# First part written out with rows of mean one and centred weights, and GpSimd's second root of a turn placed ahead of its four scatters

## The chip, the cores and the metric

The kernel runs on one core of a Trainium2 chip, as a single launch. The metric is device time in microseconds (us). The kernel before was run three times: 723.29, 719.65 and 718.92 us, a median of 719.65 us. The engines are named as in the profile: PE (TensorE), PEld (its weight loads), DVE (VectorE), ACT (ScalarE), POOL (GpSimd) and SP (SyncE, which issues transfers).

## What is computed

The input is `x`, 128 graphs of 128 nodes with 128 features (float32), and `adj`, 128 adjacency matrices of 128 x 128 (int32). Cut to what matters:

```python
def gnn(feat, adj, W, a_1, a_2, a_12, W_1, W_2):
    h = feat @ W
    logits = (h @ a_1)^T + h @ a_2 + (h @ a_12) @ h^T
    e = where(adj > 0, leaky_relu(logits, 0.2), -9e15)
    h_out = feat @ W_1 + (softmax(e) @ feat) @ W_2
    return elu(h_out)

def ffn(x, W1, b1, Wg, bg, Wd, bd):           # 8 experts
    H = gelu(x @ W1 + b1)                     # 128 -> 512
    probs = softmax(H @ Wg + bg)
    e = argmax(probs)
    return probs[e] * (H @ Wd[e] + bd[e])     # the best expert only

x = x + gnn(layernorm(x), adj, ...)
x = x + ffn(layernorm(x), ...)
```

A layernorm subtracts a row's mean and divides by the square root of its variance plus 1e-5. There are no scale and shift.

## The kernel before

**Two parts.** The first part goes over the 128 graphs in 32 groups of four (`NG`, `TPG`), does the graph layer, the second layernorm, the hidden layer and the gate, and scatters every row of 132 numbers (128 features, probability, token number, mean and reciprocal deviation) to the region of its expert in a DRAM tensor `rows`. The second part reads tiles of 128 rows of one expert back, 136 tiles in 34 groups of four, does hidden layer and expert matrix, and scatters the results to `out` (line 452).

**Turns.** Each engine has its own function `slot`, called once for each turn t. It names the steps in the order in which this engine is to do them, and each step works on group t minus a fixed number (`back(t, by, NG)`). So eight groups are in work at a time, at different stages. A step waits on semaphores that other engines' steps raise (`after`, `hold`, `plain`). Each engine works strictly in the order of its own list. With 32 groups and steps up to seven turns behind, the first part has 39 turns, 0 to 38: turns 0 to 6 have no scatters yet, turns 7 to 38 have four each; a first root is there in turns 0 to 31.

**Written out and looped.** `slots` writes the first 12 turns of the first part out (`PEEL1`), runs the next 20 as five rounds of a hardware loop of four turns, and writes the last 7 out. In the second part 8 turns are written out (`PEEL2`), then come six rounds of four, then the rest. In a loop the numbers waited for are registers, and `hold` adds a tiny instruction on one element (line 245 on POOL, 247 on DVE) that carries the waits.

**What POOL does in a turn.** In this order: `add` (line 402) adds the two halves of elu and the input into `rowb`, for group t-4; `send` (line 425) scatters four tiles of group t-7; `power` for the second layernorm (lines 390 and 392, out to `rowb`, the second root) for group t-4; `power` for the first layernorm (out to `rstd`, the first root) for group t; `number` (lines 411 and 413) writes token numbers.

**What DVE does in a turn.** In this order, in the main: the second normalisation `xn` of group t-5 (line 1008, waits for the second root of the turn before); routing steps; the first normalisation `fn` of group t-1 (line 906, waits for the first root of the turn before); `rr` and `ex` of elu for group t-4 (lines 979 and 981); the softmax division `pr` (line 968); `xT_lo` (line 1019); the copy of `f2` out of PSUM (lines 926 and 927); statistics of the second layernorm (lines 989 and 998, which raise `stats2` for the second root); leaky (line 937); statistics of the first layernorm of group t (lines 887 and 896, which raise `stats`); and the gate's small steps (lines 1033 to 1056).

**Logits.** The term h a_2 of the logits is a vector `vcol`, a 129th column of the product with W_2 (`w2v`), that DVE scales (lines 916, 917) and ACT adds as a bias in four calls of relu, one for each graph (line 752). The term h a_1 comes in as a bias when `gT` is copied (line 726). The mask enters by a product with `far`, one for each graph (line 522).

Of the kernel before, what the change touches and what calls it, by code (L numbers as in the profile page):

```python
# [14 lines left out]
P = 128  # L15
# [27 lines left out]


def back(t, by, n_groups):

    n = t.n - by
    if isinstance(n, int) and not 0 <= n < n_groups:
        return None
    return Group(n, t.ring - by)  # L50


def after(eng, sem, g, ago=0, per=1, last=None):


    n = (g.n - ago + 1) * per
    if isinstance(n, int):
        if n <= 0:
            return
        if last is not None:  # L60
            n = min(n, last * per)
    eng.wait_ge(sem, n)


def build(nc, x, adj, g_w, g_a1, g_a2, g_a12, g_w1, g_w2, f_w1, f_b1, f_wg, f_bg, f_wd, f_bd, rows, out):
# [11 lines left out]
    DEPTH1, PEEL1 = 7, 12  # L77
    DEPTH2, PEEL2 = 4, 8

    ctx = ExitStack()  # L80
    with ctx:
# [51 lines left out]
        mv = sb("mv", [P, 2, TPG, 2])  # L133
        ve = sb("ve", [P, 2, TPG])
# [5 lines left out]
        vcol = sb("vcol", [P, 2, TPG])  # L140
# [67 lines left out]
        def bank(b):  # L208
# [9 lines left out]
        names = ["stats", "var_eps", "rstd_ok", "fn_ok", "fT_ps", "fT_ok", "g_ps", "gT_ok", "f2_ps", "f2_ok", "vcol_ok",  # L218
                 "lg_ps", "relu_ok", "mask_ok", "leaky_ok", "nmax_ok", "probs", "rsum_ok", "probs_n", "pT_ps", "pT_ok",
                 "hout_ps", "expm", "elu_neg", "elu_pos", "x2_ok", "bn_ok", "bn2_ok",  # L220
# [14 lines left out]
        def hold(eng, *waits):  # L235


            waits = [w for w in waits if w]
            for s, n in waits:
                eng.wait_ge(s, n)  # L240
            if any(not isinstance(n, int) for _, n in waits):
                one = spare[:, used_spare[0]:used_spare[0] + 1]
                used_spare[0] += 1
                if eng.engine == mybir.EngineType.Pool:
                    nc.gpsimd.tensor_tensor(one, half[0:1, 0:1], half[0:1, 0:1], ALU.add)  # L245
                else:
                    nc.vector.memset(one, 0.0)
# [5 lines left out]
        def of(sem_, g, ago=0, per=1):  # L253

            n = (g.n - ago + 1) * per
            return None if isinstance(n, int) and n <= 0 else (sem_, n)

        def landed(sem_, g, per, ago=0):


            if isinstance(g.n, int):
                n = ((g.n - g.two) // 2 + 1 - ago // 2) * 16 * per
                return (sem_, n) if n > 0 else None
            return (sem_, (g.n + (2 - g.two - ago)) * (8 * per))
# [23 lines left out]
        def _(sp):  # L288
            def load_weights(n):

                if n == 0:
                    for dst, src in ((w_sb[:], g_w), (a12_sb[:], g_a12), (a_sb[:, 0:1], g_a1), (a_sb[:, 1:2], g_a2),
                                     (w2v[:, 0:C], g_w2), (bg[0:1, :], f_bg.rearrange("(o e) -> o e", o=1))):
                        sp.dma_start(dst, src, allow_slow_non_contiguous=True).then_inc(gat_loaded, 16)
                if n == 1:
                    sp.wait_ge(consts, 23)
                    for dst, src in ((w1g[:], g_w1), (w1f[:], f_w1), (b1f[:], f_b1.rearrange("(h p) -> p h", p=P)),
# [8 lines left out]
            def load(t):  # L306
# [5 lines left out]
                if not isinstance(g.n, int):  # L312
                    sp.dma_start(xb[:, g.ring], x_g[bass.ds(g.n, 1)].rearrange("o n t c -> (o n) t c")
                                 ).then_inc(x_in[g.ring], 16)
                elif g.n != 3:
                    sp.dma_start(xb[:, g.ring], x_g[g.n]).then_inc(x_in[g.ring], 16)
                if isinstance(g.n, int) and g.n == 0:
                    load_weights(0)
                if isinstance(g.n, int) and g.n == 2:
                    sp.dma_start(xb[:, 3], x_g[3]).then_inc(x_in[3], 16)  # L320
                after(sp, S["mask_ok"], g, 2)
                sp.dma_start(adjb[:, g.two], adj_g[g.n] if isinstance(g.n, int) else
                             adj_g[bass.ds(g.n, 1)].rearrange("o n t c -> (o n) t c")).then_inc(adj_in[g.two], 16)
                if isinstance(g.n, int) and g.n > 0:
                    load_weights(g.n)

            slots(sp, load, NG, 0, PEEL1)
# [4 lines left out]
            def load_rows(t):  # L332
# [5 lines left out]
                for b in range(TPG // 2 if isinstance(q.n, int) and q.n < 2 else TPG):  # L338
# [3 lines left out]
            slots(sp, load_rows, NQ, 0, PEEL2)  # L342
# [4 lines left out]
        def _(pool):  # L347
# [8 lines left out]
            nc.gpsimd.memset(half[:], -0.5).then_inc(consts, 1)  # L356
            nc.gpsimd.memset(upto[:], 1.0).then_inc(consts, 1)
# [7 lines left out]
            pool.wait_ge(consts, 13)  # L365
# [16 lines left out]
            pool.wait_ge(consts, 23)  # L382
# [55 lines left out]
            slots(pool, slot, NG, DEPTH1, PEEL1)  # L438
# [19 lines left out]
            slots(pool, send_out, NQ, DEPTH2, PEEL2)  # L458

        @block.tensor  # L460
        def _(pe):

            pe.wait_ge(ident_ok, 2)
            pe.wait_ge(gat_loaded, 16 * 6)
            nc.tensor.transpose(ps[:, 0, 0:P], w_sb[:], ident[:])
            nc.tensor.transpose(ps[:, 0, P:2 * P], a12_sb[:], ident[:]).then_inc(setup_pe, 1)
            pe.wait_ge(consts, 23)
            pe.wait_ge(setup_dve, 2)
            nc.tensor.matmul(ps[:, 1, 0:C], a12T[:], wT[:], start=True, stop=True)
            nc.tensor.matmul(ps[:, 1, 256:258], wT[:], a_sb[:], start=True, stop=True)  # L470
            nc.tensor.matmul(ps[:, 1, 320:320 + NE], ones_row[:], bg[0:1, :], start=True, stop=True).then_inc(setup_pe, 1)
            pe.wait_ge(setup_dve, 6)
            nc.tensor.matmul(ps[:, 2, 0:C], wT[:], a12wT[:], start=True, stop=True).then_inc(setup_pe, 1)
            pe.wait_ge(setup_dve, 7)
# [21 lines left out]
            def t_f2(t):  # L496
# [5 lines left out]
                if not (isinstance(n, int) and n <= 0):  # L502
                    pe.wait_ge(S["hid_ok"], n)
                after(pe, S["pos_ok"], g, 5)
                after(pe, S["carried"], g, 5)
# [744 lines left out]
```

## Time and profile before

| what | value |
|---|---|
| median of 3 runs | 719.65 us (718.92 to 723.29) |
| profiled execution, its own time | 722.0 us |
| its span | 720.2 us |
| granted TensorE clock, mean | 0.962 |
| PE busy | 620.5 us (86%) |
| DVE busy | 516.1 us (72%) |
| ACT busy | 462.9 us (64%) |
| POOL busy | 451.1 us (63%) |
| chain that ended last | PE 35%, POOL 23%, issue 22%, DVE 9% |
| first part | from the start to about 460 us |
| second part | from about 460 us to the end |

The profile is of one execution, and its times are from the span's start. Busy shares are averages over the two parts. The chain that ended last is followed back from the last instruction; "issue" in it is time in which an engine waited for nothing that the profile shows.

### The profile page before, as it was taken

The numbers are of one execution on the slowest core, as the hardware profiler recorded it, in microseconds if no ns is written. First come the engines' busy times: TensorE is split into PE (matmuls) and PEld (weight loads), VectorE is DVE, ScalarE is ACT, GpSimd is POOL, SyncE is SP. The second block draws the span as 40 slices with busy tenths as digits, with TensorE's granted clock in tenths as the row PEclk, the third lists the DMA queues.
The fourth block names the chain that finished last, engine by engine and source line by source line (L and its number), as shares of the span: only waits on it lengthen the run. The fifth ranks groups of instructions, "written<-read, shape, count | busy, mean of one in ns | idle before, by whom it ended". The sixth has DMA issues, their size and how long they took to land.

```text
span 720.2 us, 18264 instructions
## 1 busy us (share of the span) xinstructions
PE 620.5 (86%) x4458; PEld 510.0 (71%) x4459; DVE 516.1 (72%) x2173; ACT 462.9 (64%) x972; POOL 451.1 (63%) x692
## 2 busy tenths in 40 slices
PE   3789989898898898898898885089999999999994
PEld 2667777676676677676676653079889898998993
DVE  4689999888889889889789853445656555565651
ACT  1569989898897888888788974054444444444540
POOL 5134777777777777777777664406555565655566
PEclk9999999999999999999999997589999999999998
DMA  5522121211211212112111000313232222323220
GB/s 136 159 62 67 54 78 57 75 57 49 77 55 53 72 52 69 59 48 77 55 44 52 25 27 24 91 28 84 72 82 69 79 78 68 81 70 80 71 64 29
DMA packets 66302, 47.33 MB, mean 66 GB/s; under 512 B 9143, under 2 KB 60855, under 8 KB 66258
## 3 DMA queue, kind: packets, MB, share of 16 engines
q1 hardware_dynamic: 56626, 29.15, 15.1%
q0 software_dynamic: 8480, 17.13, 7.4%
q10 hardware_dynamic: 1152, 0.54, 0.3%
q8 instruction: 19, 0.31, 0.2%
q14 instruction: 25, 0.20, 0.1%
HBM read 29.13 MB, written 18.17 MB: 66 GB/s over the span
## 4 chain that ended last, share of the span: by engine, by line
PE 35%; POOL 23%; issue 22%; DVE 9%; ACT 1%; POOLq 1%; DMA 1%; SPq 0%; DVEq 0%; ACTq 0%
PE ps L693 15%; POOL rows L425 12%; PE ps L570 6%; PE ps L572 5%; PE ps L571 5%; POOL rowb L392 3%; DVE fn L906 2%; PE ps L662 2%; POOL rstd L392 2%; DVE xn L1008 2%; POOL ve L390 2%; POOL spare L245 2%; POOL out L452 1%; DVE pr L968 1%; DVE ex L981 1%
## 5 line engine op out<-in xcount | busy, mean ns | idle before, releaser
L452 POOL DMA_INDIRECT out<-xb,desti x136 | 133.4, 981 | 50.0 <-issue 49.7
L425 POOL DMA_INDIRECT rows<-rowb,desti x128 | 132.1, 1032 | 43.8 <-issue 35.9
L841 ACT ACTIVATE hT<-ps,b1f 128x512 f32<-128x512 f32 x136 | 89.9, 691 | 88.6 <-PE ps L572 88.2
L693 PE MATMUL ps<-wd,hT 128*128 x1088 | 126.9, 275 | 0.0
L693 PEld LDWEIGHTS ps<-wd,hT 128*128 128x128 f32 x1088 | 124.2, 192 | 0.1
L570 PE MATMUL ps<-xT_hi,w_hi 128*128 128x512 f32 x264 | 116.2, 440 | 8.4 <-ACT xT_hi L781 2.9
L572 PE MATMUL ps<-xT_lo,w_hi 128*128 128x512 f32 x264 | 107.3, 406 | 0.0
L571 PE MATMUL ps<-xT_hi,w_lo 128*128 128x512 f32 x264 | 107.0, 405 | 0.0
L1215 DVE SCALAR_TENSOR_TENSOR xb<-ps,rowb,xb 128x128 f32<-128x128 f32 x136 | 38.3, 344 | 73.5 <-PE ps L693 73.5
L402 POOL TENSOR_TENSOR rowb<-ex,rr 128x512 f32<-128x512 f32 x32 | 46.3, 1447 | 69.6 <-DVE ex L981 40.7
L790 ACT ACTIVATE hT<-ps,b1f 128x512 f32<-128x512 f32 x128 | 82.4, 690 | 3.8 <-PE ps L572 3.3
L570 PEld LDWEIGHTS ps<-xT_hi,w_hi 128*128 128x128 f32 x264 | 51.2, 194 | 25.9 <-issue 8.9
L572 PEld LDWEIGHTS ps<-xT_lo,w_hi 128*128 128x128 f32 x264 | 51.3, 194 | 12.4
L1008 DVE TENSOR_SCALAR xn<-rowb 128x128 f32<-128x128 f32 x128 | 35.6, 341 | 33.2 <-POOL rowb L392 33.2
L752 ACT ACTIVATE relu<-ps,vcol 128x128 f32<-128x128 f32 x128 | 36.6, 368 | 33.9 <-PE ps L523 33.5
L832 ACT CAST xT_hi<-ps 128x512 fp32r<-128x512 f32 x34 | 19.9, 586 | 58.3 <-PE ps L662 58.3
L571 PEld LDWEIGHTS ps<-xT_hi,w_lo 128*128 128x128 f32 x264 | 51.6, 196 | 8.0 <-issue 0.2
L549 PE MATMUL ps<-w1g,fT 128*128 128x128 f32 x256 | 50.1, 278 | 0.0
L550 PE MATMUL ps<-f,pT 128*128 128x128 f32 x256 | 50.0, 277 | 0.0
L764 ACT ACTIVATE pr<-lg,nmax 128x128 f32<-128x128 f32 x128 | 49.4, 390 | 0.0
L449 POOL TENSOR_TENSOR turn<-half 1x1 f32<-1x1 f32 x34 | 6.8, 199 | 67.6 <-DVE xb L1215 67.6
L523 PE MATMUL ps<-fT,gT 128*128 128x128 f32 x256 | 46.5, 303 | 0.0
(152 smaller groups left out, 1445.8 us busy)
## 6 DMA issues: line engine op xcount, KB each, us to landing
rowb<-rows SPq DMA_DIRECT2D x132, 66.0 KB
xb<-x SPq DMA_DIRECT2D x32, 256.0 KB, 2.9
adjb<-adj SPq DMA_DIRECT2D x32, 256.0 KB, 3.3
out<-xb,desti POOLq DMA_INDIRECT x136, 2.3
rows<-rowb,desti POOLq DMA_INDIRECT x128, 2.3
bd_all<-L_ffn_bd SPq DMA_DIRECT2D x1, 512.0 KB, 5.9
rows<-padrow ACTq DMA_DIRECT2D x4, 66.0 KB, 2.0
rows<-padrow SPq DMA_DIRECT2D x4, 66.0 KB, 1.8
```

The source lines that it names most:

```text
L425: nc.gpsimd.indirect_dma_start(rows[:, :], bass.IndirectOffsetOnAxis(desti[:, g.ring, b:b + 1], 0), rowb[:, g.ring, b, :], None, bounds_ch ...
L452: nc.gpsimd.indirect_dma_start(out_rows[:, :], bass.IndirectOffsetOnAxis(ctok[:, q.ring, b:b + 1], 0), cout[:, q.ring, b, :], None, bounds ...
L549: nc.tensor.matmul(bank(B_H)[:, b, :], fT[:, g.ring, b * P:(b + 1) * P], w1g[:], start=True, stop=False)
L550: m = nc.tensor.matmul(bank(B_H)[:, b, :], pT[:, g.two, b * P:(b + 1) * P], f2[:, g.ring, b, :], start=False, stop=True)
L570: nc.tensor.matmul(acc, w_hi, hi, start=True, stop=False)
L571: nc.tensor.matmul(acc, w_lo, hi, start=False, stop=False)
L572: return nc.tensor.matmul(acc, w_hi, lo, start=False, stop=True)
L693: m = nc.tensor.matmul(bank(B_Y + q.two)[:, b, :], chT[:, q.two, h, b * P:(b + 1) * P], wd[:, bass.ds(w * (NCH * C) + h * C, C)], start=(h ...
L764: nc.scalar.activation(pr[:, g.two, b, :], lg[:, g.two, b, :], ACT.Exp, bias=nmax[:, g.two, b:b + 1], accum_out=psumr[:, g.two, b:b + 1]). ...
L790: nc.scalar.activation(hT[:, g.two, h, :], ps[:, HID_BANK[h], :], ACT.Gelu, bias=b1f[:, h:h + 1]).then_inc(S["hid_ok"], 1)
L841: nc.scalar.activation(chT[:, q.two, h, :], ps[:, C_HID + h, :], ACT.Gelu, bias=b1f[:, h:h + 1]).then_inc(C_["hid"], 1)
L1008: m = V.tensor_scalar(xn2[:, g.two, b, :], rowb[:, g.ring, b, 0:C], rowb[:, g.ring, b, MEAN:MEAN + 1], rowb[:, g.ring, b, RSTD:RSTD + 1], ...
```

## The change

There are four edits.

1. **All turns are written out.** `slots` has no loop left, in either part, and with it the one-element instructions of `hold` go.
2. **Rows of mean one.** POOL works out std = (variance + eps) times its reciprocal root and below = mean - std (the new `shift`, behind the first root), and DVE normalises with (x - below) * rstd, which is the layernorm plus one. W, W_1 and W_2 are centred at the start, so that the ones carry the terms of a_1 and a_2 inside the one product `pair`, and a -1 inside h_out. `vcol`, `uv` and `w2v` go; relu is one instruction, the product with `far` is one, and `f2` fits one bank and is copied at once.
3. **The sum of elu moves.** POOL's `add` goes. DVE's second step of elu goes too, and a new DVE step `d_x2` forms min(ex, 1) + rr straight into `rowb`.
4. **POOL's order.** The second root now stands ahead of the four scatters.

```diff
-def slots(eng, emit, n_groups, depth, peeled):
-    looped = (n_groups - peeled) // RING * RING
-    for t in range(peeled):
-        emit(Group(t, t))
-    with eng.Fori(peeled // RING, (peeled + looped) // RING) as k:
-        for j in range(RING):
-            emit(Group(k * RING + j, j))
-    for t in range(peeled + looped, n_groups + depth):
-        emit(Group(t, t))
+def slots(emit, n_groups, depth):
+    for t in range(n_groups + depth):
+        emit(t)
...
         def hold(eng, *waits):
-            waits = [w for w in waits if w]
-            for s, n in waits:
-                eng.wait_ge(s, n)
-            if any(not isinstance(n, int) for _, n in waits):
-                one = spare[:, used_spare[0]:used_spare[0] + 1]
-                ...
-                    nc.gpsimd.tensor_tensor(one, half[0:1, 0:1], half[0:1, 0:1], ALU.add)
+            for wait in waits:
+                plain(eng, wait)
...
-            def add(t):
-                g = back(t, 4, NG)
-                ...
-                after(pool, S["elu_pos"], g)
-                after(pool, S["elu_neg"], g)
-                plain(pool, landed(sent[g.two], g, TPG, RING))
-                nc.gpsimd.tensor_tensor(rowb[:, g.ring, :, 0:C], ex[:, g.two], rr[:, g.two],
-                                        ALU.add).then_inc(S["x2_ok"], 1)
+            def shift(t):
+                g = back(t, 0, NG)
+                ...
+                hold(pool, of(S["rstd_ok"], g))
+                nc.gpsimd.tensor_tensor(std[:, g.two], ve[:, g.two], rstd[:, g.two], ALU.mult).then_inc(S["std_ok"], 1)
+                hold(pool, of(S["std_ok"], g))
+                nc.gpsimd.tensor_tensor(below[:, g.two], mv[:, g.two, :, 0], std[:, g.two],
+                                        ALU.subtract).then_inc(S["below_ok"], 1)
...
             def slot(t):
-                add(t)
-                send(t, range(TPG))
                 power(t, 4, "stats2", "var_eps2", ve2, lambda g: rowb[:, g.ring, :, RSTD],
                       lambda g: rowb[:, g.ring, :, RSTD], "rstd2_ok", "xn_ok")
+                send(t, range(TPG))
                 power(t, 0, "stats", "var_eps", ve, lambda g: mv[:, g.two, :, 1],
                       lambda g: rstd[:, g.two], "rstd_ok", "fn_ok")
+                shift(t)
                 number(t)
...
-                for b in range(TPG):
-                    nc.tensor.matmul(bank(B_L)[:, b, :], far[:], maskb[:, g.two, b, :], start=True, stop=False)
+                nc.tensor.matmul(ps[:, B_L, :], far[:], maskb[:, g.two].rearrange("p t c -> p (t c)"), start=True, stop=False)
+                for b in range(TPG):
...
-                for b in range(TPG):
-                    m = nc.scalar.activation(relu[:, g.two, b, :], bank(B_L)[:, b, :], ACT.Relu,
-                                             bias=vcol[:, g.two, b:b + 1], scale=1.0 - SLOPE)
-                m.then_inc(S["relu_ok"], 1)
+                nc.scalar.activation(relu[:, g.two], bank(B_L), ACT.Relu,
+                                     scale=1.0 - SLOPE).then_inc(S["relu_ok"], 1)
...
                 dve.wait_ge(setup_pe, 1)
-                V.tensor_copy(wT[:], ps[:, 0, 0:P]).then_inc(setup_dve, 1)
+                dve.wait_ge(consts, 24)
+                V.tensor_reduce(wmean[:], ps[:, 0, 0:P], AX.X, ALU.add).then_inc(setup_dve, 1)
                 V.tensor_copy(a12T[:], ps[:, 0, P:2 * P]).then_inc(setup_dve, 1)
+                V.tensor_scalar(center[:], ident[:], -1.0 / C, None, ALU.add).then_inc(setup_dve, 1)
+                dve.wait_ge(setup_dve, 3)
+                V.tensor_scalar(wmean[:], wmean[:], 1.0 / C, None, ALU.mult).then_inc(setup_dve, 1)
+                dve.wait_ge(setup_dve, 4)
+                V.tensor_scalar(wT[:], ps[:, 0, 0:P], wmean[:], None, ALU.subtract).then_inc(setup_dve, 1)
+                V.tensor_scalar(a1_all[:], ones_f[:], a_sb[:, 0:1], 1.0 / C, ALU.mult, ALU.mult)
+                V.tensor_scalar(a2_all[:], ones_f[:], a_sb[:, 1:2], 1.0 / C, ALU.mult, ALU.mult)
...
-                after(dve, S["rstd_ok"], g)
+                after(dve, S["below_ok"], g)
...
-                    m = V.tensor_scalar(fn[:, g.two, b, :], xb[:, g.ring, b, :], mv[:, g.two, b, 0:1],
+                    m = V.tensor_scalar(fn[:, g.two, b, :], xb[:, g.ring, b, :], below[:, g.two, b:b + 1],
                                         rstd[:, g.two, b:b + 1], ALU.subtract, ALU.mult)
...
-                V.scalar_tensor_tensor(rr[:, g.two], bank(B_H), 0.0, xb[:, g.ring], ALU.max,
+                V.scalar_tensor_tensor(rr[:, g.two], bank(B_H), -1.0, xb[:, g.ring], ALU.max,
                                        ALU.add).then_inc(S["elu_pos"], 1)
-                V.tensor_scalar(ex[:, g.two], ex[:, g.two], 1.0, -1.0, ALU.min, ALU.add).then_inc(S["elu_neg"], 1)
+            def d_x2(t):
+                g = back(t, 4, NG)
+                ...
+                plain(dve, landed(sent[g.two], g, TPG, RING))
+                after(dve, S["elu_pos"], g)
+                V.scalar_tensor_tensor(rowb[:, g.ring, :, 0:C], ex[:, g.two], 1.0, rr[:, g.two], ALU.min,
+                                       ALU.add).then_inc(S["x2_ok"], 1)
...
                 d_route(t, 3)
+                d_x2(t)
                 d_probs(t)
-                d_v(t)
                 d_probs_n(t)
```

**POOL, one written-out turn of the first part, before.** In brackets are the semaphores that an instruction waits for.

```order
L402 TENSOR_TENSOR rowb<-ex,rr 128x4x128 [waits sent0,elu_neg,elu_pos]
L425 DMA rows<-rowb,desti 132224x132 [waits tok_ok,rstd2_ok,sent1,prob_ok,desti_ok]
L425 DMA rows<-rowb,desti 132224x132 x3
L390 TENSOR_SCALAR ve<-rowb 128x4 [waits stats2]
L392 TENSOR_TENSOR rowb<-ve,half 128x4 [waits xn_ok,var_eps2]
L390 TENSOR_SCALAR ve<-mv 128x4 [waits stats]
L392 TENSOR_TENSOR rstd<-ve,half 128x4 [waits fn_ok,var_eps]
L411 CAST rowb<-tok 128x4 [waits tok_next,x2_ok]
L413 TENSOR_SCALAR tok<-tok 128x4 [waits tok_ok]
```

The same turn of the changed kernel:

```order
L359 TENSOR_SCALAR ve<-rowb 128x4 [waits stats2]
L361 TENSOR_TENSOR rowb<-ve,half 128x4 [waits xn_ok,var_eps2]
L394 DMA rows<-rowb,desti 132224x132 [waits tok_ok,rstd2_ok,sent0,prob_ok,desti_ok]
L394 DMA rows<-rowb,desti 132224x132 x3
L359 TENSOR_SCALAR ve<-mv 128x4 [waits stats]
L361 TENSOR_TENSOR rstd<-ve,half 128x4 [waits fn_ok,var_eps]
L369 TENSOR_TENSOR std<-ve,rstd 128x4 [waits rstd_ok]
L371 TENSOR_TENSOR below<-mv,std 128x4 [waits std_ok]
L380 CAST rowb<-tok 128x4 [waits tok_next,x2_ok]
L382 TENSOR_SCALAR tok<-tok 128x4 [waits tok_ok]
```

The add is gone, the wait for `stats2` is now the first thing in the turn, with the scatters behind it, and two small steps stand between the first root and the token numbers.

**DVE, from the first normalisation to the softmax division, before, written out:**

```order
L906 TENSOR_SCALAR fn<-xb,mv,rstd 128x128 [waits fT_ps,rstd_ok]
L906 TENSOR_SCALAR fn<-xb,mv,rstd 128x128 x3
L1087 TENSOR_REDUCE dest<-pos 128x4 [waits pos_hot]
L1069 RECIPROCAL rowb<-gs 128x4 [waits gs_ok]
L979 SCALAR_TENSOR_TENSOR rr<-ps,xb 128x512 [waits expm,x2_ok,hout_ps]
L981 TENSOR_SCALAR ex<-ex 128x512
L1090 CAST desti<-dest 128x4 [waits dest_ok]
L961 RECIPROCAL rsum<-psumr 128x4 [waits probs]
L916 TENSOR_SCALAR vcol<-ps 128x3 [waits relu_ok,f2_ps]
L917 TENSOR_SCALAR vcol<-ps 128x1
L968 TENSOR_TENSOR pr<-pr,rsum 128x512 [waits rsum_ok]
```

The same stretch of the changed kernel:

```order
L873 TENSOR_SCALAR fn<-xb,below,rstd 128x128 [waits fT_ps,below_ok]
L873 TENSOR_SCALAR fn<-xb,below,rstd 128x128 x3
L1051 TENSOR_REDUCE dest<-pos 128x4 [waits pos_hot]
L1033 RECIPROCAL rowb<-gs 128x4 [waits gs_ok]
L935 SCALAR_TENSOR_TENSOR rr<-ps,xb 128x512 [waits expm,x2_ok,hout_ps]
L1054 CAST desti<-dest 128x4 [waits dest_ok]
L944 SCALAR_TENSOR_TENSOR rowb<-ex,rr 128x4x128 [waits elu_pos,sent0]
L917 RECIPROCAL rsum<-psumr 128x4 [waits probs]
L924 TENSOR_TENSOR pr<-pr,rsum 128x512 [waits rsum_ok]
```

The first normalisation waits for `below_ok` where it waited for `rstd_ok`; the sum into `rowb` is DVE's, and waits for the scatters (`sent0`) that last used its buffer.

## Rows read from the trace of the kernel before

**Rows 1.** Timeline of POOL, written-out turns: start, duration, engine, line, out<-in, count, idle before.

```profile
103.61 1.26 POOL L402 TENSOR_TENSOR rowb<-ex,rr 128x512 f32<-128x512 f32 x1 [1.91 <-DVE rr L979]
105.05 1.36 POOL L425 DMA_INDIRECT rows<-rowb,desti  x1 [0.17 <-issue]
...
109.26 0.97 POOL L425 DMA_INDIRECT rows<-rowb,desti  x1 [0.30 <-issue]
...
112.23 1.04 POOL L392 TENSOR_TENSOR rstd<-ve,half 128x4 f32<-128x4 f32 x1
113.23 0.19 POOL L411 CAST rowb<-tok 128x4 int32<-128x4 f32 x1
113.51 0.32 POOL L413 TENSOR_SCALAR tok<-tok 128x4 f32<-128x4 f32 x1
```

**Rows 2.** Timeline of DVE, the turn after it.

```profile
113.40 1.11 DVE L906 TENSOR_SCALAR fn<-xb,mv,rstd 128x128 f32<-128x128 f32 x4
...
114.61 0.65 DVE L979 SCALAR_TENSOR_TENSOR rr<-ps,xb 128x512 f32<-128x512 f32 x1
115.19 0.41 DVE L981 TENSOR_SCALAR ex<-ex 128x512 f32<-128x512 f32 x1
...
115.80 1.76 DVE L968 TENSOR_TENSOR pr<-pr,rsum 128x512 f32<-128x512 f32 x1
...
118.08 0.54 DVE L926 COPY f<-ps 128x384 f32<-128x384 f32 x1
...
120.11 0.37 DVE L998 BATCH_NORM_AGGREGATE rowb<-bn 128x2 f32<-128x6 f32 x4
```

**Rows 3.** Timeline of POOL: starts of the add in turns 7, 12, 32 and 35.

```profile
66.91 1.29 POOL L402 TENSOR_TENSOR rowb<-ex,rr 128x512 f32<-128x512 f32 x1 [3.65 <-DVE ex L981]
...
128.09 1.78 POOL L402 TENSOR_TENSOR rowb<-ex,rr 128x512 f32<-128x512 f32 x1 [2.06 <-DVE ex L981]
...
390.98 1.26 POOL L402 TENSOR_TENSOR rowb<-ex,rr 128x512 f32<-128x512 f32 x1 [1.63 <-DVE rr L979]
...
424.67 1.27 POOL L402 TENSOR_TENSOR rowb<-ex,rr 128x512 f32<-128x512 f32 x1 [3.13 <-DVE rr L979]
```

**Rows 4.** Groups by line of POOL in two looped turns (180 to 206.7).

```profile
L245 POOL TENSOR_TENSOR spare<-half 1x1 f32<-1x1 f32 x14 | 3.3, 232 | 0.8 <-POOL ve L390 0.5
```

**Rows 5.** Timeline of DVE, a looped turn.

```profile
206.78 0.69 DVE L968 TENSOR_TENSOR pr<-pr,rsum 128x512 f32<-128x512 f32 x1
```

**Rows 6.** Timeline of POOL in turn 5, where it waits for the second layernorm's statistics.

```profile
48.30 0.23 POOL L390 TENSOR_SCALAR ve<-rowb 128x4 f32<-128x4 f32 x1 [1.87 <-DVE rowb L998]
48.61 1.04 POOL L392 TENSOR_TENSOR rowb<-ve,half 128x4 f32<-128x4 f32 x1
```

**Rows 7.** Last line of the view of line 425's instructions.

```profile
DMA to landing us min/median/max: 2.3/2.3/4.0
```

**Rows 8.** Stretches: busy us of each engine, then granted PE clock, DMA share, GB/s.

```profile
244.00:248.00 4.00, 2.39 (x21) 1.98 (x20) 4.00 (x13) 2.14 (x7) 2.20 (x5) 1.00 0.28 84
248.00:252.00 4.00, 4.00 (x12) 2.61 (x12) 3.47 (x17) 3.14 (x4) 3.09 (x4) 0.62 0.26 81
128.00:377.00 249.00, 219.76 (x1671) 170.56 (x1670) 213.22 (x1004) 210.28 (x476) 190.16 (x342) 0.99 0.20 61
```

**Rows 9.** Chain of waits, second part: start, duration, what (32 expert products of a turn).

```profile
480.07 3.57 PE ps L693 x32
...
507.36 3.57 PE ps L693 x32
514.68 3.57 PE ps L693 x32
...
689.11 3.57 PE ps L693 x32
```

**Rows 10.** Timeline of ACT, the four relus of a turn.

```profile
116.43 1.14 ACT L752 ACTIVATE relu<-ps,vcol 128x128 f32<-128x128 f32 x4 [0.46 <-PE ps L523]
```

**Rows 11.** Timeline of DVE, the last step of the weights' preparation.

```profile
9.81 0.29 DVE L864 COPY pair<-ps 128x128 f32<-128x128 f32 x1 [0.88 <-PE ps L473]
```

More of the change, by code:

```diff
@@ L133, in build @@
         mv = sb("mv", [P, 2, TPG, 2])
+        std = sb("std", [P, 2, TPG])
+        below = sb("below", [P, 2, TPG])
         ve = sb("ve", [P, 2, TPG])
@@ L255, in of @@
             n = (g.n - ago + 1) * per
-            return None if isinstance(n, int) and n <= 0 else (sem_, n)
+            return (sem_, n) if n > 0 else None
         def landed(sem_, g, per, ago=0):
[L261 to L264, printed above, removed]
+            n = ((g.n - g.two) // 2 + 1 - ago // 2) * 16 * per
+            return (sem_, n) if n > 0 else None
         block = ctx.enter_context(nc.Block())
@@ L311, in load @@
                 after(sp, S["elu_pos"], g, RING)
[L312 to L315, printed above, removed]
+                if g.n != 3:
                     sp.dma_start(xb[:, g.ring], x_g[g.n]).then_inc(x_in[g.ring], 16)
-                if isinstance(g.n, int) and g.n == 0:
+                if g.n == 0:
                     load_weights(0)
-                if isinstance(g.n, int) and g.n == 2:
+                if g.n == 2:
                     sp.dma_start(xb[:, 3], x_g[3]).then_inc(x_in[3], 16)
                 after(sp, S["mask_ok"], g, 2)
-                sp.dma_start(adjb[:, g.two], adj_g[g.n] if isinstance(g.n, int) else
-                             adj_g[bass.ds(g.n, 1)].rearrange("o n t c -> (o n) t c")).then_inc(adj_in[g.two], 16)
-                if isinstance(g.n, int) and g.n > 0:
+                sp.dma_start(adjb[:, g.two], adj_g[g.n]).then_inc(adj_in[g.two], 16)
+                if g.n > 0:
                     load_weights(g.n)
-            slots(sp, load, NG, 0, PEEL1)
+            slots(load, NG, 0)
             pad(sp, range(0, NE, 2))
@@ L336, in load_rows @@
                 after(sp, C_["out"], q, RING)
-                for b in range(TPG // 2 if isinstance(q.n, int) and q.n < 2 else TPG):
+                for b in range(TPG // 2 if q.n < 2 else TPG):
                     r = sp.value_load(row_tab[0:1, bass.ds(q.n * TPG + b, 1)], min_val=0, max_val=NE * REGION)
                     sp.dma_start(crow[:, q.ring, b, :], rows[bass.ds(r, P), :]).then_inc(rows_in[q.ring], 16)
-            slots(sp, load_rows, NQ, 0, PEEL2)
+            slots(load_rows, NQ, 0)
             for i in range(2):
@@ L501, in t_f2 @@
                 n = (g.n - 4) * NCH + 3
-                if not (isinstance(n, int) and n <= 0):
+                if n > 0:
                     pe.wait_ge(S["hid_ok"], n)
-                after(pe, S["pos_ok"], g, 5)
-                after(pe, S["carried"], g, 5)
                 for b in range(TPG):
-                    m = nc.tensor.matmul(ps_f2[:, b, :] if b < F2_IN else ps_f2b[:, 0, :],
-                                         fT[:, g.ring, b * P:(b + 1) * P], w2v[:], start=True, stop=True)
+                    m = nc.tensor.matmul(bank(B_F2)[:, b, :], fT[:, g.ring, b * P:(b + 1) * P], w2g[:],
+                                         start=True, stop=True)
                 m.then_inc(S["f2_ps"], 1)
@@ L577, in t_hid @@
                     return
-                if isinstance(g.n, int) and g.n == 0:
+                if g.n == 0:
                     pe.wait_ge(w1_parts, 2)
@@ L585, in t_hid @@
                     n = g.n * NCH + (0, -2, -2, 1)[h]
-                    if not (isinstance(n, int) and n <= 0):
+                    if n > 0:
                         pe.wait_ge(S["hid_ok"], n)
@@ L623, in t_rank @@
                 after(pe, S["carried"], g, 1)
-                after(pe, S["f2_ok"], g, -4, last=NG)
                 for b in range(TPG):
@@ L671, in c_hid @@
                 n = q.n * NCH + h - (NCH - 1)
-                if not (isinstance(n, int) and n <= 0):
+                if n > 0:
                     pe.wait_ge(C_["hid"], n)
@@ L725, in a_gT @@
                 after(act, S["lg_ps"], g, 2)
-                nc.scalar.activation(gT[:, g.two], ps[:, B_G, :], ACT.Identity, bias=uv[:, 0:1]).then_inc(S["gT_ok"], 1)
+                nc.scalar.copy(gT[:, g.two], ps[:, B_G, :]).then_inc(S["gT_ok"], 1)
             def a_pT(t):
@@ L772, in a_expm @@
                 after(act, S["x2_ok"], g, 2)
-                nc.scalar.activation(ex[:, g.two], bank(B_H), ACT.Exp).then_inc(S["expm"], 1)
+                nc.scalar.activation(ex[:, g.two], bank(B_H), ACT.Exp, bias=1.0).then_inc(S["expm"], 1)
             def a_xT(t):
@@ L1092, in slot @@
             def slot(t):
-                filling = isinstance(t.n, int) and t.n < RING
+                filling = t < RING
                 if filling:
```

138 lines of the change are left out of this document (55 added, 83 removed).

## The prediction

> **What bounds the kernel now.** I read the two halves apart, since the page's shares mix them. In the second part PE is never idle: the chain of waits is a row of expert products, one block each turn [rows 9]. In the first part no engine is full. The long stretch of looped turns, 128 to 377 [rows 8], holds 19 turns, so each has 249/19 = 13.1 us, of which ACT works 11.1, DVE 11.2, PE 11.6 (its durations overlap) and POOL 10.0. A turn that is longer than all of these is a ring of waits. The POOL timeline [rows 1] shows it: POOL sits idle 1.91 us until DVE's elu, adds (1.26), and sends four scatters at once, from 104.87 to 110.23, 5.36 us. Behind them come both roots, and DVE's normalisations wait for these [rows 2]. So the ring is: elu on DVE, add, scatters, two roots, normalisations, elu. It takes (128.09 - 66.91)/5 = 12.2 us in written-out turns and (390.98 - 128.09)/20 = 13.1 us in looped ones [rows 3]. The difference is the one-element instructions, 7 a turn of 0.23 us on POOL [rows 4], less what they hide.
>
> **The ring after the change.** The reader should put two facts of the order side by side. POOL's turn t now begins with the wait for `stats2` of turn t, and the scatters and the first root stand behind it. On DVE, `stats2` of turn t is raised after `fn` of turn t, and `fn` of turn t+1 waits for POOL's first root and `shift` of turn t. That closes a new ring: DVE from `fn` to `stats2`, then all of POOL's turn, then `fn` again. Nothing in it overlaps. Before, `stats2` was long there when POOL reached the second root, since the scatters went first; only elu, early in DVE's turn, was in the ring.
>
> DVE's half. From the start of `fn` to the end of the second aggregate it is 113.40 to 120.48, 7.08 us [rows 2]. Off this: the division `pr` took 1.76 us here, beside the add on POOL, and takes 0.69 where it doesn't meet the add in this way [rows 5], so -1.07 now that POOL has no add. The second elu step, 0.33 from start to start; the two `vcol` steps, about 0.12; the second copy of `f2`, about 0.08. Added: the sum into `rowb`, which no row shows. It lies between the elu step on 512 elements (0.41) and the one that reads PSUM (0.65) [rows 2]; I take 0.62, near the latter, which is the same instruction with two operands, with its wait for `rr`. That gives 7.08 - 1.07 - 0.33 - 0.12 - 0.08 + 0.62 = 6.1 us.
>
> POOL's half. Where POOL waited for this aggregate already, the second root began 0.31 us after its first step and took 1.04 [rows 6]; with 0.08 for the signal that is 1.43. The scatters with their gap: 5.36 [rows 1]. The first root: 0.31 + 1.04, with a start a little late, 1.4. `shift` is two steps on 128x4, each waiting for the one before. The nearest rows are the cast and the step behind it, 0.28 from start to start [rows 1], and 0.23 for a sum of one element [rows 4]; the far bound is the root, also a step of two operands on 128x4, at 1.04. I take 0.28 each, 0.56 in all (at the far bound 2.1), since a product and a difference are nearer to the sum. Together 1.43 + 5.36 + 1.4 + 0.56 = 8.8 us.
>
> So a turn is 6.1 + 8.8 = **14.9 us**. The ring holds from `fn` of turn 7 to `fn` of turn 32, 25 turns: 372.5 us. Before, the same 25 turns took 390.98 - 66.91 = 324.1 us [rows 3]. **+48.4 us**. The written-out turns are in this sum: without the new ring, the loop's 0.9 us in 20 turns would be a gain of 18.
>
> **The other terms.**
> - Second part written out. 30 turns from 480.07 to 689.11 take 209.0 us; a written-out one takes (507.36 - 480.07)/4 = 6.82, but the first past a loop's edge 7.32 [rows 9]. 30 x 6.82 = 204.6: **-4.4 us**. Here rows and rule can differ on whether code that is twice as long runs as well; the written-out stretch shows no stall. The Trainium skill (Runtime: NRT & Kernel Launch, Instruction fetch mechanics) says that instructions are fetched ahead in sequence and that a taken branch can stall; the edge of 0.5 us agrees with it.
> - Preparing the weights, one chain to `pair` at 9.81 [rows 11]. It gains a reduce, two waits for short steps, three copies' worth of DVE work (0.2 to 0.3 each), one more load ahead (0.45) and four products on PE (about 0.4 each): +2.8. All filling turns stand behind it.
> - ACT's relu: four calls took 1.14 [rows 10]; one call on 512 elements should take about 0.69. In the filling turns 2 to 6 ACT is on the way: up to -2.2. Later the ring hides it. With the line above: **+1 us** (bounds 0 and +3).
> - The joined product with `far`, the shorter waits of f2, the second step of elu: inside turns where PE and ACT have spare time; nothing, as the ring has 2.7 us more than a written-out turn that held all their work.
> - Turns 33 to 35. There is no `fn` to wait for, but the sum into `rowb` must wait until the scatters of the turn before have landed: the last starts 1.43 + 0.17 + 4.2 = 5.8 us after the aggregate and lands 2.3 later [rows 7]. From there to the next aggregate are 4.3, 3.7 and 2.4 us of DVE's steps. So these turns take about 12.5, 12 and 10.6, 35 us, against 33.7 from 390.98 to 424.67 [rows 3]. Against that, the last second root is there 1.4 us after its statistics and not behind scatters. Net **-2 us** (bounds -6 and +1).
>
> Sum on the profiled execution: 722.0 + 48.4 - 4.4 + 1 - 2 = 765.0 us. That execution is 2.35 us above the median of 719.65, so I forecast **763 us**, 6% slower.
>
> **The rivals.**
> *TensorE at half clock becomes the bound (slower still).* In the new turn PE waits about 1.9 us for `fn` and 1.5 for the division, close together. In the trace such a pair of waits (busy 2.39 of 4 us, clock 1.00) stood right before a stretch with the clock at 0.62, that is partly at 1.2 GHz [rows 8]. The Trainium skill (TensorE: Matmul & The Clock Gate, Part 1) says that the clock falls to half after an idle window and comes back after a busy one; by it nearly every new turn would hold a slow stretch. A slow stretch of about 4 us costs 2 us of PE's work, and the turn has 2.7 us to spare, so I hold it hidden. If it lasted 8 us, 4 us less 2.7 would show: 1.3 x 25 = +33, **796 us**. Against it: PE that is slow is also idle less. Chance 0.09.
>
> *The new ring doesn't bind (faster).* If POOL's stretch from `stats2` to `below` fitted into what DVE does between the aggregate and the next `fn` (5.2 us in rows 2 and the turn after), the turn would be ACT's or DVE's: ACT 11.1 less 0.45. With 11 us: 25 x 11 = 275, -49, and with the small terms **668 us**. This decides once POOL's 8.8 us were under about 5; the scatters alone are 5.36. For it speaks only that they might be quicker while DVE is idle: the waits of 0.30 between them and 0.97 each hardly moved in any turn [rows 1]. Chance 0.04.
>
> *The ring is there but shorter, with a turn as before (no change).* It takes 13.1 us: both halves would have to be 0.9 us shorter each, for instance the scatters at 1.0 us each without gaps and DVE's half at 5.3. Then 722.0 - 4.4 + 1 - 2 = 716.6, or **714 us** on the median. Chance 0.04, and 0.02 for what lies between it and the forecast's range.
>
> *The edit does not do what it says.* The order that stands in the sections above shows each step in its place, so I give this nothing.
>
> **How the numbers follow.** The forecast has 0.81. Its own range: a turn between 14.3 and 15.7 us (DVE's half 5.8 to 6.5, scatters 5.2 to 5.6, `shift` 0.45 to 1.0) is -15 to +20, the small terms -6 to +5; both ends at once are unlikely, so 746 to 785. To hold 8 in 10 with the part of the clock rival that is near, I widen to **745 to 792**. A difference of under 1% (7 us) is about what runs of this kernel, which spread by 0.6%, can't tell from none. Chances: faster 0.04, within 1% 0.04, slower 0.92.
>
> **What the profile after would show.** Right: POOL idle 5 to 6 us each turn ahead of its second root's first step, released by DVE's aggregate; DVE idle 3 us or more ahead of `fn`, released by POOL's `below`; no wait ahead of `xn`; the first of the four scatters within 0.2 us of the second root; starts of the second root 14.9 us apart; `pr` at 0.7 us in every turn; expert products 6.82 us apart throughout. Wrong: POOL waiting little, or a turn that ends on ACT; scatters that shrink; a granted clock in turns 7 to 32 under 0.8 with `fn` no longer waiting; `shift` steps near 1 us each.

## The result and the profile after

The changed kernel takes **762.56 us** (761.56 to 765.38, 4 runs), against 719.81 us for the kernel before in its 4 runs. The ratio is 1.059, with a 95% interval of 1.0553 to 1.0628: 6% slower. The forecast was 763 us. The profiled execution took 765.38 us, with a span of 763.6 us.

The page of the changed kernel, its busy rows and the chain that ended last (busy us, share of the span, instructions):

```profile
PE 632.8 (83%) x4338; PEld 519.2 (68%) x4368; DVE 505.1 (66%) x2041; ACT 445.2 (58%) x876; POOL 383.9 (50%) x585
...
PEclk9999998899998999998999989958999999999998
...
issue 39%; PE 31%; POOL 24%; DVE 2%; POOLq 1%; DMA 1%; ACT 1%; SPq 1%; DVEq 0%; ACTq 0%
...
L359 POOL TENSOR_SCALAR ve<-rowb 128x4 f32<-128x4 f32 x32 | 7.1, 222 | 193.8 <-DVE rowb L962 193.8
...
L873 DVE TENSOR_SCALAR fn<-xb,below,rstd 128x128 f32<-128x128 f32 x128 | 35.6, 342 | 69.2 <-POOL below L371 69.1
```

DVE, ACT and POOL are all busy for less time than before, POOL by 67 us, and the kernel is slower. The last two rows hold the cause: POOL now sits idle 193.8 us ahead of the first step of the second root, until DVE's aggregate, and DVE sits idle 69.2 us ahead of `fn`, until POOL's `below`. Each waits for the other.

POOL's timeline for one turn (start, duration, instruction, idle before), the counterpart of [rows 1]:

```profile
221.67 0.22 POOL L359 TENSOR_SCALAR ve<-rowb 128x4 f32<-128x4 f32 x1 [5.99 <-DVE rowb L962]
221.97 1.04 POOL L361 TENSOR_TENSOR rowb<-ve,half 128x4 f32<-128x4 f32 x1
223.19 1.10 POOL L394 DMA_INDIRECT rows<-rowb,desti  x1 [0.18 <-issue]
...
227.14 0.97 POOL L394 DMA_INDIRECT rows<-rowb,desti  x1 [0.30 <-issue]
228.13 0.24 POOL L359 TENSOR_SCALAR ve<-mv 128x4 f32<-128x4 f32 x1
228.46 1.04 POOL L361 TENSOR_TENSOR rstd<-ve,half 128x4 f32<-128x4 f32 x1
...
229.86 0.20 POOL L371 TENSOR_TENSOR below<-mv,std 128x4 f32<-128x4 f32 x1
```

And DVE's, the turn before and the start of the next, the counterpart of [rows 2]:

```profile
215.25 1.11 DVE L873 TENSOR_SCALAR fn<-xb,below,rstd 128x128 f32<-128x128 f32 x4 [2.00 <-POOL below L371]
...
216.46 0.66 DVE L935 SCALAR_TENSOR_TENSOR rr<-ps,xb 128x512 f32<-128x512 f32 x1
...
217.22 0.69 DVE L944 SCALAR_TENSOR_TENSOR rowb<-ex,rr 128x512 f32<-128x512 f32 x1
...
218.04 0.69 DVE L924 TENSOR_TENSOR pr<-pr,rsum 128x512 f32<-128x512 f32 x1
...
221.22 0.37 DVE L962 BATCH_NORM_AGGREGATE rowb<-bn 128x2 f32<-128x6 f32 x4
...
230.09 1.12 DVE L873 TENSOR_SCALAR fn<-xb,below,rstd 128x128 f32<-128x128 f32 x4 [3.51 <-POOL below L371]
```

Read them as one ring. `fn` starts at 215.25, the aggregate ends at 221.59: 6.34 us on DVE. POOL begins 0.08 later, and `fn` starts at 230.09: 8.50 us on POOL. Nothing overlaps, and the turn is 14.84 us.

### The profile page after: what moved, and what is told of

Same layout as the page of the kernel before. It is cut to its first block, busy times and chain, and to the rows that moved or that the text cites. A ratio compares the mean times of both kernels' runs of the same rounds, so it can differ in the third digit from the quotient of the medians.

```text
span 763.6 us, 16712 instructions
## 1 busy us (share of the span) xinstructions
PE 632.8 (83%) x4338; PEld 519.2 (68%) x4368; DVE 505.1 (66%) x2041; ACT 445.2 (58%) x876; POOL 383.9 (50%) x585
## 4 chain that ended last, share of the span: by engine, by line
issue 39%; PE 31%; POOL 24%; DVE 2%; POOLq 1%; DMA 1%; ACT 1%; SPq 1%; DVEq 0%; ACTq 0%
PE ps L658 15%; POOL rows L394 14%; PE ps L536 4%; PE ps L538 4%; PE ps L537 4%; POOL rstd L361 4%; PE ps L627 2%; POOL ve L359 2%; POOL out L421 1%; POOL tok L382 1%; POOL below L371 1%; POOL std L369 1%; POOL rowb L361 1%; POOL rowb L380 1%; PE ps L466 0%
## 5 line engine op out<-in xcount | busy, mean ns | idle before, releaser
L536 PE MATMUL ps<-xT_hi,w_hi 128*128 128x512 f32 x264 | 121.6, 461 | 7.4 <-issue 2.0
L537 PE MATMUL ps<-xT_hi,w_lo 128*128 128x512 f32 x264 | 111.9, 424 | 0.0
L538 PE MATMUL ps<-xT_lo,w_hi 128*128 128x512 f32 x264 | 111.6, 423 | 0.0
L359 POOL TENSOR_SCALAR ve<-rowb 128x4 f32<-128x4 f32 x32 | 7.1, 222 | 193.8 <-DVE rowb L962 193.8
L873 DVE TENSOR_SCALAR fn<-xb,below,rstd 128x128 f32<-128x128 f32 x128 | 35.6, 342 | 69.2 <-POOL below L371 69.1
L536 PEld LDWEIGHTS ps<-xT_hi,w_hi 128*128 128x128 f32 x264 | 54.1, 205 | 22.4 <-issue 6.0
L538 PEld LDWEIGHTS ps<-xT_lo,w_hi 128*128 128x128 f32 x264 | 54.3, 206 | 13.8
L456 PE MATMUL ps<-ident,fn 128*128 128x128 f32 x128 | 22.4, 303 | 48.0 <-DVE fn L873 47.4
L537 PEld LDWEIGHTS ps<-xT_hi,w_lo 128*128 128x128 f32 x264 | 54.4, 206 | 8.5 <-issue 0.2
L456 PEld LDWEIGHTS ps<-ident,fn 128*128 128x128 f32 x128 | 15.2, 153 | 52.5 <-DVE fn L873 48.5
```

Source lines behind the costliest of these rows:

```text
L536: nc.tensor.matmul(acc, w_hi, hi, start=True, stop=False)
L537: nc.tensor.matmul(acc, w_lo, hi, start=False, stop=False)
L538: return nc.tensor.matmul(acc, w_hi, lo, start=False, stop=True)
```

## The experiments

Nine kernels were run, each beside runs of the kernel before on the same chip (medians of 720.57 to 722.12 us), so ratios are given.

**The scatters first again.** In the changed kernel, POOL's order alone is put back:

```diff
             def slot(t):
+                send(t, range(TPG))
                 power(t, 4, "stats2", ...)
-                send(t, range(TPG))
                 power(t, 0, "stats", ...)
                 shift(t)
                 number(t)
```

> The changed kernel with POOL's turn in the old order: scatters, second root, first root, shift, token numbers. Theory (ring through the wait for stats2 with the scatters behind it): the scatters then start at the route step, 2 us after fn, and overlap DVE's half; the ring is 2.0 + 5.4 + 1.4 + 1.4 + 0.6 = 10.8 us, near ACT's own 10.6, so a turn of about 11.2 us and 763 - 25 x 3.65 = 672 us. Rival (the time went to DVE's extra step, or to TensorE at half clock): 763 us, within 10.

Measured: 669.28 us, ratio 0.9293 (0.9278 to 0.9309). POOL's timeline:

```profile
201.70 1.10 POOL L394 DMA_INDIRECT rows<-rowb,desti  x1 [2.38 <-DVE desti L1054]
...
212.95 1.11 POOL L394 DMA_INDIRECT rows<-rowb,desti  x1 [2.37 <-DVE desti L1054]
```

The turn is 11.25 us, and the first scatter goes as soon as the routing step has its targets, well before the aggregate. So edit 4 by itself costs 93 us, and the other three together gain 51.

**The order of the roots in the kernel before.** The kernel before, with only its POOL order changed:

```diff
             def slot(t):
                 add(t)
-                send(t, range(TPG))
                 power(t, 4, "stats2", ...)
+                send(t, range(TPG))
                 power(t, 0, "stats", ...)
                 number(t)
```

> The kernel before with nothing changed but POOL's order: add, second root, scatters, first root, token numbers. Theory: the same ring closes, DVE 6.5 to 7.1, root 1.6, scatters 5.4, first root 1.9 with its one-element instructions, so a turn of 15.0 to 15.8 us against 13.1: 720 + 25 x 2.5 = 782 us (770 to 795). Rival (the centred rows and the new DVE step made the loss): 720 us, within 7.

Measured: 780.6 us, ratio 1.0833 (1.0815 to 1.0851). The two waits, from the timelines of POOL and DVE:

```profile
225.59 0.18 POOL L245 TENSOR_TENSOR spare<-half 1x1 f32<-1x1 f32 x1 [3.56 <-DVE rowb L998]
```

```profile
218.41 1.13 DVE L906 TENSOR_SCALAR fn<-xb,mv,rstd 128x128 f32<-128x128 f32 x4 [4.36 <-POOL rstd L392]
```

The first of the two is the one-element instruction that carries the wait for `stats2` in a looped turn. From turn 12 on, turns of about 14.8 and 16.2 us mostly alternate, 15.45 on average over 25 turns, and why they differ was not found out. The same pair of waits is there without any of the other edits. The ring belongs to the order, and centred rows and DVE's new step are not needed for it.

**Both roots first, and two scatters on either side.** In the changed kernel:

```diff
# both roots first
                 power(t, 4, "stats2", ...)
-                send(t, range(TPG))
                 power(t, 0, "stats", ...)
                 shift(t)
+                send(t, range(TPG))
                 number(t)
...
# two and two
                 power(t, 4, "stats2", ...)
-                send(t, range(TPG))
+                send(t, (0, 1))
                 power(t, 0, "stats", ...)
                 shift(t)
+                send(t, (2, 3))
                 number(t)
```

> The changed kernel with both roots and shift ahead of the scatters. Theory: the scatters leave the ring, which becomes DVE's own turn of about 10 us or ACT's of 10.6; a turn of about 11 us, 668 us. If the wait for stats2 itself were the price, whatever stands behind it, it stays near 763 us.

> The changed kernel with two of the four scatters behind shift: second root, two scatters, first root, shift, two scatters, token numbers. Theory: what stands between the wait for stats2 and below counts one for one, so a turn is 14.85 - 2 x 1.27 = 12.3 us and the time 763 - 25 x 2.54 = 699 us. If something else held the turn (clock, ACT), the gain is smaller than half of that.

Measured: 817.37 us, ratio 1.1371 (1.1313 to 1.1429), and 789.05 us, ratio 1.0956 (1.0907 to 1.1005). Both forecasts failed, and on the wrong side. With both roots first, DVE's timeline shows the sum into `rowb` in two turns that follow each other, and POOL's the last scatter between them:

```profile
202.96 0.69 DVE L944 SCALAR_TENSOR_TENSOR rowb<-ex,rr 128x512 f32<-128x512 f32 x1 [4.53 <-DMA rows<-rowb,desti]
...
220.14 0.69 DVE L944 SCALAR_TENSOR_TENSOR rowb<-ex,rr 128x512 f32<-128x512 f32 x1 [4.58 <-DMA rows<-rowb,desti]
```

```profile
216.94 0.98 POOL L394 DMA_INDIRECT rows<-rowb,desti  x1 [0.30 <-issue]
```

The wait is for a transfer. `rowb` has four buffers: group n uses the one that group n-4 had, and group n-4 is scattered one turn before the sum of group n is formed. Scatters put late in a turn land in the middle of the next one, 3.2 us after the start of the last at 216.94, and DVE stands still ahead of the sum, with `pr`, the aggregate and all that follows behind it. That is a second ring, of 17.2 us. (1.6 us of it are POOL's wait for the statistics of the first layernorm, which DVE forms late here because it waits as long for TensorE's gate product.) I had named this very wait for turns 33 to 35, and left it out here.

With two scatters on either side the same wait takes the place of the first ring. Of the waits of this run (total us, times, longest us, between 100 and 430) the largest on DVE is

```profile
DVE rowb L945 <- DMA rows<-rowb,desti: 65.0, 20, 5.7
```

and `fn` waits for `below` for 5.4 us in all, against 61.5 us in the changed kernel between 90 and 430. The turn is 15.95 us on average. How much of it the buffer costs is not shown, since more buffers were given only to the run with both roots first.

**The same with eight buffers.** To tell that apart from a price of the wait for `stats2` itself, the run with both roots first was given eight buffers of `rowb` and `desti` in the first part:

```diff
-        rowb = sb("rowb", [P, RING, TPG, ROW])
+        rowb = sb("rowb", [P, 8, TPG, ROW])
...
-        desti = sb("desti", [P, RING, TPG], I32)
+        desti = sb("desti", [P, 8, TPG], I32)
...
-                plain(dve, landed(sent[g.two], g, TPG, RING))
+                plain(dve, landed(sent[g.two], g, TPG, 8))
...
```

> The run with both roots ahead of the scatters (it took 817 us), with 8 buffers in place of 4 for rowb and desti in the first part. Theory now: there the sum into rowb on DVE waited 4.5 us a turn for the scatters of the turn before to land, since they used the same buffer; with 8 buffers that wait goes, a turn is 11 to 11.5 us and the time 665 to 680 us. If the wait for stats2 at the head of POOL's turn cost by itself, it stays over 740 us.

Measured: **665.55 us**, ratio 0.9214 (0.9198 to 0.9229), the fastest kernel of this study. POOL's timeline:

```profile
204.84 0.22 POOL L359 TENSOR_SCALAR ve<-rowb 128x4 f32<-128x4 f32 x1 [1.12 <-DVE rowb L962]
...
216.09 0.22 POOL L359 TENSOR_SCALAR ve<-rowb 128x4 f32<-128x4 f32 x1 [1.57 <-DVE rowb L962]
```

POOL still begins its turn with the wait for the aggregate, yet the turn is 11.25 us. The wait by itself costs nothing. What costs is work that someone else needs behind it: the scatters between it and the first root in the changed kernel, the scatters' landing in the run with both roots first.

**Without shift.** DVE subtracts the mean itself and waits for the first root. This kernel leaves out the terms that the ones carry, and it is there for its time alone:

```diff
-                shift(t)
...
-                after(dve, S["below_ok"], g)
+                after(dve, S["rstd_ok"], g)
...
-                    m = V.tensor_scalar(fn[:, g.two, b, :], xb[:, g.ring, b, :], below[:, g.two, b:b + 1],
+                    m = V.tensor_scalar(fn[:, g.two, b, :], xb[:, g.ring, b, :], mv[:, g.two, b, 0:1],
```

> The changed kernel without shift: DVE subtracts the mean itself and waits for the first root, so rows have mean zero and the products of the graph layer lack the terms that the ones carry. Theory: the two steps stand in the ring one for one, 0.55 us in 25 turns: 763 - 14 = 749 us. If they were hidden: 763 us, within 4.

Measured: 748.92 us, ratio 1.0372 (1.0344 to 1.04). POOL's timeline:

```profile
213.09 0.22 POOL L359 TENSOR_SCALAR ve<-rowb 128x4 f32<-128x4 f32 x1 [5.98 <-DVE rowb L961]
...
227.39 0.22 POOL L359 TENSOR_SCALAR ve<-rowb 128x4 f32<-128x4 f32 x1 [5.98 <-DVE rowb L961]
```

A turn of 14.30 us, 0.55 less than 14.85. Two steps of 0.20 us each with their signals count in full, 25 times: the ring adds up one for one.

**TensorE kept busy.** In the changed kernel, TensorE gets products that nobody reads where it would idle:

```diff
...
                 t_lg(t)
+                t_warm(t, 28)
                 t_fT(t)
+                t_warm(t, 14)
                 t_pT(t)
```

> The changed kernel with products that nobody reads on TensorE in turns 8 to 31, 28 ahead of the transposes of fn and 14 behind them, 128 columns each, so that it does not idle there. Theory: the granted clock of the first part rises from 0.91 to 0.97 or more and the time stays at 763 us within 4, since the slow stretches lie beside the wait of DVE for below. Rival (the half clock is part of the loss): 10 us or more are gained.

Measured: 761.4 us, ratio 1.054 (1.0522 to 1.0557), against 1.059 (1.0553 to 1.0628) for the changed kernel. The same stretch of both, first the changed kernel, then this one (busy us of PE, PEld, DVE, ACT, POOL, then the granted clock):

```profile
90.00:320.00 230.00, 190.31 (x1323) 147.08 (x1337) 169.23 (x744) 164.82 (x346) 115.96 (x190) 0.92 0.18 54
```

```profile
90.00:320.00 230.00, 210.95 (x1983) 172.17 (x1982) 168.52 (x737) 161.50 (x344) 114.68 (x189) 1.00 0.18 55
```

The clock goes from 0.92 to 1.00, and the time stays, with turns of 14.85 us. The slow stretches of the changed kernel are real and are not on the path.

**The kernel before, written out.** Edit 1 alone: `slots` emits every turn, in both parts.

```diff
-    for t in range(peeled):
-        emit(Group(t, t))
-    with eng.Fori(peeled // RING, (peeled + looped) // RING) as k:
-        ...
-    for t in range(peeled + looped, n_groups + depth):
+    for t in range(n_groups + depth):
         emit(Group(t, t))
```

> The kernel before with every turn of both parts written out and nothing else changed. Theory: 20 looped turns of 13.1 us become 12.2 (-18) and the second part loses its loop edges (-4): 720 - 22 = 698 us. If code that is twice as long had to be waited for, the gain would be under 10 us.

Measured: 697.32 us, ratio 0.9662 (0.9646 to 0.9678). The gain is 25 us against the 722.12 us of the kernel before on the same chip. The longer code was not waited for.

**The sum of elu back on POOL.** The run with the scatters first, with edit 3 undone:

```diff
             def slot(t):
+                add(t)
                 send(t, range(TPG))
...
+                V.tensor_scalar(ex[:, g.two], ex[:, g.two], 1.0, None, ALU.min).then_inc(S["elu_neg"], 1)
...
-                d_x2(t)
```

> The changed kernel with POOL's old order and the sum of elu back on POOL at the head of its turn (DVE keeps min(ex, 1) as a step of its own). It differs from the run with the scatters first (669 us) in edit 3 alone. Theory: the sum stands ahead of the scatters in the ring, 1.3 us plus its meeting with the softmax division on the port that the two engines share: a turn of 12.4 to 12.8 us against 11.25, 669 + 25 x 1.35 = 703 us. If ACT bounded the turn anyway, it is 669 us, within 5.

Measured: 708.21 us, ratio 0.9823 (0.9779 to 0.9867). POOL's and DVE's timelines:

```profile
207.77 1.26 POOL L369 TENSOR_TENSOR rowb<-ex,rr 128x512 f32<-128x512 f32 x1 [1.85 <-DVE ex L947]
...
220.29 1.28 POOL L369 TENSOR_TENSOR rowb<-ex,rr 128x512 f32<-128x512 f32 x1 [1.86 <-DVE ex L947]
```

```profile
207.88 1.70 DVE L934 TENSOR_TENSOR pr<-pr,rsum 128x512 f32<-128x512 f32 x1
```

A turn of 12.52 us here and 12.65 on average over 25, and `pr`, which starts while the sum is under way on POOL, takes 1.70 us again. So the steps from the kernel before are, by ratios of 720 us: edit 1, -24; edit 2 with POOL's sum left, +12 (696 to 707); edit 3, -38 (707 to 669); edit 4, +93. Edit 2's price lies in the turns. POOL's second root of turns 7 and 32, in the kernel before written out and then in this one:

```profile
74.97 0.55 POOL L385 TENSOR_SCALAR ve<-rowb 128x4 f32<-128x4 f32 x1
...
379.12 0.47 POOL L385 TENSOR_SCALAR ve<-rowb 128x4 f32<-128x4 f32 x1
```

```profile
73.91 0.78 POOL L359 TENSOR_SCALAR ve<-rowb 128x4 f32<-128x4 f32 x1
...
390.14 0.47 POOL L359 TENSOR_SCALAR ve<-rowb 128x4 f32<-128x4 f32 x1
```

The 25 turns take 304.2 and 316.2 us, 0.48 a turn more, close to the 0.55 that `shift` took in the run without it. The longer preparation of the weights doesn't show, as turn 7 comes no later. That it is `shift` alone was not run apart.

## Why the prediction was right

**The new ring was the forecast, and is what is there.** Turns 7 and 32 by POOL's second root, and turn 35:

```profile
72.61 0.22 POOL L359 TENSOR_SCALAR ve<-rowb 128x4 f32<-128x4 f32 x1 [7.13 <-DVE rowb L962]
...
445.11 0.22 POOL L359 TENSOR_SCALAR ve<-rowb 128x4 f32<-128x4 f32 x1 [5.99 <-DVE rowb L962]
...
479.67 0.22 POOL L359 TENSOR_SCALAR ve<-rowb 128x4 f32<-128x4 f32 x1 [3.52 <-DVE rowb L962]
```

25 turns in 372.5 us, 14.9 us each, the forecast to the tenth; against the 324.1 of [rows 3] that is +48.4. The two halves were each off by a little, in opposite directions, so this closeness is partly luck:
- DVE's half was put at 6.1 and is 6.34. The sum into `rowb` adds 0.72, not 0.62: it takes 0.69, as the step that reads PSUM does, and first waits for `rr`. And the two `vcol` steps had been free before, since they filled the wait for the reciprocal; I had counted 0.12 for them. The division at 0.69 us was right.
- POOL's half was put at 8.8 and is 8.50. The first scatter takes 1.10 in place of the 1.36 of [rows 1], now that no sum on 512 elements stands ahead of it; with the gap ahead of them the four take 5.10, just under the 5.2 to 5.6 that the prediction allowed. `shift` took 0.56, as put: the cast's row was the right neighbour, and the far bound, the root's 1.04 each, was far off.

**The other terms.** In the second part the expert products begin (chain of waits):

```profile
527.57 3.57 PE ps L658 x32
...
732.33 3.57 PE ps L658 x32
```

That is 204.8 us for 30 turns against the 209.0 of [rows 9], -4.3 for a forecast of -4.4. The last step of the weights' preparation starts at 12.80 us (DVE's timeline) against the 9.81 of [rows 11], +3.0 for +2.8:

```profile
12.80 0.29 DVE L834 COPY pair<-ps 128x128 f32<-128x128 f32 x1 [1.74 <-PE ps L445]
```

Of these, 1.7 us are left at `fn` of turn 7, where the forecast was +1. The other 1.3 were made up in the filling turns, by the prediction's account through ACT's shorter relu (0.60 us for one call); no run took that apart. Turns 33 to 35 took 34.6 us (445.11 to 479.67) for 35, against 33.7. The last scatter starts 67.7 us after `fn` of turn 32 where it was 70.4: -2.7 for -2. The sum of the terms is 48.4 + 1.7 - 2.7 - 4.3 = 43.1, and the spans differ by 43.4.

**The rivals.** Half the clock as the bound: the slow stretches came nearly as that rival said, a clock of 0.57 over one 4 us stretch, and of 0.50, the level of 1.2 GHz throughout, over another, but the slack held them, as the run with the busy TensorE shows. PE was busy for 0.71 us of the 4 us ahead of the first (clock 1.00), and for 1.40 us of the 4 us ahead of the second (clock 0.99). That fits the rule that the prediction cited from the Trainium skill (TensorE: Matmul & The Clock Gate, Part 1). The stretches:

```profile
200.00:204.00 4.00, 0.71 (x5) 0.50 (x6) 3.56 (x12) 0.98 (x2) 0.64 (x4) 1.00 0.10 30
204.00:208.00 4.00, 4.00 (x11) 2.81 (x12) 3.47 (x15) 2.33 (x3) 1.12 (x2) 0.57 0.34 102
...
220.00:224.00 4.00, 4.00 (x21) 3.02 (x20) 3.95 (x23) 3.60 (x7) 2.07 (x3) 1.00 0.09 26
...
232.00:236.00 4.00, 3.46 (x12) 2.79 (x13) 3.94 (x11) 1.17 (x2) 0.00 (x0) 0.50 0.44 131
```

A slow stretch only eats into DVE's wait: after the one at 204, `fn` waited 2.00 us for `below`, after the stretch at full clock at 220 it waited 3.51, and both turns are about 14.85 us long. The slack that the prediction put at 2.7 us was thus 3.5, and in the turns between 90 and 440 it was never used up: the shortest of these waits is 1.37 us. The prediction's sign of "3 us or more" ahead of `fn` came only in the turns without a slow stretch; the mean is 2.7. The faster rival, in which the ring doesn't bind, gave 668 us, worked out on the profiled execution; less the 2.35 us that the forecast takes off, it is 665. That is near what the kernel does as soon as the ring is opened (669 and 666 us), so its price was about right and its condition was not met.

**What failed** are two expectations behind the prediction, the ones for both roots first and for two and two. The step that failed is the same in both: I took the scatters out of the ring that I knew, and then its remainder or the largest load of an engine as the next limit, without walking through the waits on buffers that the moved scatters would release later.

What limits the turn of 11.25 us in the two fastest kernels was not settled by a run. The rows point at DVE's own list of steps. This is the stretch of the run with the scatters first, to be read like the two of the run with the busy TensorE:

```profile
90.00:320.00 230.00, 227.35 (x1725) 177.66 (x1726) 223.30 (x984) 211.04 (x447) 154.41 (x246) 1.00 0.25 74
```

DVE is busy 223 of 230 us, and between 100 and 350 its timeline has no wait for another engine, in this run and in the one with eight buffers. ACT is busy 211 us and waits 0.3 to 0.4 us at a time for TensorE; TensorE is busy 227 us, and its weight loads still wait up to 0.8 us a turn for DVE's `xn`. POOL has 2.4 us to spare ahead of the scatters. No run took a step off DVE or ACT.

## What to carry to other kernels

Before moving a step ahead of others on an in-order engine, ask when the thing it waits for is ready within the turn, and who waits for each step that is now behind it. If one of these is the engine that makes the thing, a ring closes, and then every step in it costs its full length each turn, however little any engine is busy. Moving the transfers out of such a ring is worth nothing if the buffer that they free is needed early in the next turn: give them a place where they start early, or more buffers.

## What the runs showed of the hardware

- The shared port of DVE and POOL. `pr` takes 0.69 us in all 32 turns of the changed kernel, where POOL has no sum, and 1.70 and 1.76 in the turns shown where it starts right behind POOL's sum. In the run with the sum on POOL the sum lasts from 207.77 to 209.03, and `pr`, begun at 207.88, ends at 209.58, as if it had waited for the end of the sum. It fits what the Trainium skill says (SBUF — State Buffer, SBUF: two separate sides), that a DVE instruction with two inputs in SBUF and a GpSimd instruction that reads SBUF exclude each other for their whole length. Taking the sum off POOL shortened DVE's half although DVE got the sum to do: from the start of `fn` to the end of the aggregate it is 6.95 us in that run and 6.34 in the one with the scatters first.
- Four of the 25 turns of the changed kernel are longer than 14.90 us, at 14.94, 15.04, 15.21 and 15.23. In the one of 15.21 a scatter took 1.32 us in place of 0.97, while DVE was at work on its small steps. With TensorE kept busy no turn is longer than 14.89 us; why was not found out.
- Landing. The scatters land 2.3 to 2.6 us after their start in the median, by run, and the wait in the run with both roots first ended 3.2 us after the last one's start, so a sum that rests on the median alone is short by almost 1 us.
